# Loading x in five pieces, checking labels on 128 partitions, and converting labels on GpSimd

**Trace summary.** The page is one execution under the profiler, slowest core; times in us unless marked ns, Lnnn a source line. Parts: engine busy times, 40 slices in busy tenths (PEclk is TensorE's granted clock), DMA queues, the critical chain, the costliest instruction groups (busy, mean ns, idle before and its releaser), DMA issues. The chain is left out here.

```text
span 1415.9 us, 21485 instructions
## 1 busy us (share of the span) xinstructions
PE 1091.7 (77%) x7014; PEld 727.3 (51%) x7064; DVE 1070.4 (76%) x1469; ACT 790.5 (56%) x1396; POOL 627.7 (44%) x373
## 2 busy tenths in 40 slices
PE   0367766766767298999999999999978672599995
PEld 0134433433434143555666666665655472488884
DVE  5688988888898622999989989898998983733333
ACT  3755555555455345767777677776766732433333
POOL 4010111111011104988988889898988950000000
PEclk9989899889998799999999999999998776699998
DMA  8389988888987225344352634335133203255551
GB/s 252 136 320 334 328 317 316 309 319 306 362 315 279 97 75 177 100 173 133 113 169 66 201 103 153 129 112 169 55 119 106 75 15 144 72 165 164 165 163 36
DMA packets 66243, 252.84 MB, mean 179 GB/s; under 512 B 8328, under 2 KB 9104, under 8 KB 53200
## 3 DMA queue, kind: packets, MB, share of 16 engines
q1 hardware_dynamic: 48896, 220.55, 46.4%
q10 hardware_dynamic: 17280, 31.46, 5.8%
HBM read 219.88 MB, written 32.11 MB: 178 GB/s over the span
## 5 line engine op out<-in xcount | busy, mean ns | idle before, releaser
L1315 DVE TENSOR_TENSOR_SCAN agg<-ps,state_fast,bx_fast 128x512 f32<-128x512 f32 x320 | 391.6, 1266 | 75.1 <-ACT ps L1247 38.2
L1021 POOL TENSOR_TENSOR bx_fast<-dtu_fast,bbc_fast 128x1024 f32<-128x1024 f32 x160 | 373.7, 2364 | 25.0 <-DVE agg L1315 12.3
L262 ACT ACTIVATE sign_out<-adj 128x2048 bf16<-128x2048 uint32 x100 | 191.0, 1910 | 151.9 <-DVE bits L286 151.6
L1247 ACT ACTIVATE ps<-dts_fast,decay_fast 128x512 f32<-128x512 f32 x320 | 217.9, 686 | 102.1 <-DVE agg L1315 95.1
L295 DVE TENSOR_TENSOR masked<-bits,ps 128x1024 bf16<-128x1024 fp8e4 x200 | 235.6, 1217 | 25.6 <-DVE bits L286 21.5
L333 PE MATMUL ps<-h_halves,masked 128*128 128x257 f16 x1600 | 232.0, 292 | 11.0 <-DVE masked L295 10.2
L1493 PE MATMUL ps<-bits_fast,h_halves 128*128 128x512 fp8e4 x800 | 194.3, 385 | 24.6 <-DVE h_halves L164 24.1
L321 PE MATMUL ps<-y_block,yt 16*128 16x512 bf16 x400 | 82.8, 419 | 165.9 <-DVE masked L295 91.4
L644 PE MATMUL ps<-h_halves,bits_l 128*128 128x257 f16 x1600 | 178.7, 275 | 33.8 <-DVE h_halves L535 33.8
L333 PEld LDWEIGHTS ps<-h_halves,masked 128*128 128x128 bf16 x1600 | 148.3, 103 | 86.8 <-issue 42.5
L644 PEld LDWEIGHTS ps<-h_halves,bits_l 128*128 128x128 fp8e4 x1600 | 156.8, 98 | 55.7 <-DVE h_halves L535 34.1
(11 more groups left out here) (263 smaller groups left out, 1188.8 us busy)
## 6 DMA issues: line engine op xcount, KB each, us to landing
adj<-in_adj SPq DMA_DIRECT2D x100, 1024.0 KB, 6.1
bbc_fast<-b_rows SPq DMA_DIRECT2D x80, 512.0 KB, 4.4
adj_compact<-bits ACTq DMA_DIRECT2D x100, 256.0 KB, 5.5
bits_fast<-adj_compact SPq DMA_DIRECT2D x40, 640.0 KB, 4.5
bits_l<-adj_compact SPq DMA_DIRECT2D x40, 640.0 KB, 4.0
cbc_fast<-b_rows SPq DMA_DIRECT2D x40, 256.0 KB, 4.7
x_cur<-in_x SPq DMA_DIRECT2D x1, 2560.0 KB, 9.3
h_block<-in_L_gnn_h SPq DMA_DIRECT2D x10, 256.0 KB, 5.9
```

The source lines that it names most:

```text
L262: act.activation(junk[:, k % 2, :], adj[:, k % RING, :].bitcast(U32), ACT.Sign, accum_out=m.nz[:, bass.ds(ib * NCH + k, 1)]).then_inc(coun ...
L1021: pool.tensor_tensor(bx[:, n % LAG, :, :], dtu[:, :, :], bbc[:, n // 2 % 4, n % 2, :].unsqueeze(1).to_broadcast([P, 2, W]), ALU.mult).then ...
L1247: act.activation(da[u % 3], dts[:, q, h, :], ACT.Exp, scale=decay[:, h * ST + n:h * ST + n + 1]).then_inc(a_ready, 1)
L1315: dve.tensor_tensor_scan(hs[:, n % LAG, h, :], da[u % 3], bx[:, n % LAG, h, :], state[:, u:u + 1], ALU.mult, ALU.add).then_inc(scan_done, 1)
```

**Timings so far.**

| | before |
|---|---|
| median of 3 runs | 1417.75 us (1417.06 to 1418.38) |
| profiled execution, its own time | 1418.05 us |
| its span in the trace | 1415.9 us |
| mean granted TensorE clock | 0.924 |
| busy, share of the span: PE | 1091.7 us, 77% |
| VectorE (DVE) | 1070.4 us, 76% |
| ScalarE (ACT) | 790.5 us, 56% |
| GpSimd (POOL) | 627.7 us, 44% |
| VectorE busy from 57.3 to 420 us | 321.69 of 362.7 us |
| DMA share, 57.3 to 420 us | 0.88 |

**Task.**

```python
h = jnp.maximum(_layernorm(x, axis=-1), 0.0)
x = x + _L0_gnn_ref(h, adj, L0_gnn_h0, L0_gnn_y)

def _L0_gnn_ref(input, A, h0, y):
    adj = A * (y @ y.T)
    row_l1 = jnp.maximum(jnp.sum(jnp.abs(adj), axis=1, keepdims=True), EPS)
    adj = adj / row_l1
    support = adj @ input
    return (1.0 - AL) * support + AL * h0
```

**Patch.** x is loaded by five transfers of eight tiles, each with a semaphore of its own; `setup` no longer waits for x, and VectorE waits for each piece just ahead of the statistics of its tiles. The label check reads the same 16 x 5120 entries as 128 x 640, and the sum of its result runs over 128 partitions. The conversion of the labels to 16 bits goes from ScalarE (two copies, ahead of its part of the layer norm) to GpSimd (two multiplications by 1.0, ahead of its wait for the normalized tiles).

```diff
-        self.ybad = sb("y_bad", [CLS, 1], FP32)
+        self.ybad = sb("y_bad", [P, 1], FP32)
...
-        yt = ctx.enter_context(nc.sbuf_tensor("yt_chk", [CLS, NP], FP32))
-        junk = ctx.enter_context(nc.sbuf_tensor("y_junk", [CLS, NP], BF16))
+        PER = P // CLS
+        yt = ctx.enter_context(nc.sbuf_tensor("yt_chk", [P, NP // PER], FP32))
+        junk = ctx.enter_context(nc.sbuf_tensor("y_junk", [P, NP // PER], BF16))
...
-            sp.dma_start(yt[:, :], a["L0_gnn_y"]).then_inc(y_in, 16)
+            sp.dma_start(yt[:, :], a["L0_gnn_y"].rearrange("c (q n) -> (c q) n", q=PER)).then_inc(y_in, 16)
             weights.on_sync(sp, a)
-            sp.dma_start(m.x[:, :, :], a["x"].rearrange("p (t d) -> p t d", d=D)).then_inc(x_in, 16)
-            sp.wait_ge(x_in, 16)
+            for g in range(T // GT):
+                at = slice(g * GT, (g + 1) * GT)
+                sp.dma_start(m.x[:, at, :], a["x"].rearrange("p (t d) -> p t d", d=D)[:, at, :]).then_inc(x_in[g], 16)
...
         for t in range(T):
+            if x_in and t % GT == 0:
+                dve.wait_ge(x_in[t // GT], 16)
             last = dve.bn_stats(stats[:, t, :], m.x[:, t, :])
...
         def _(act):
             act.sem_inc(counted, RING)
-            act.wait_ge(y_in, 32)
-            for s in range(2):
-                act.activation(y16[s * G32:s * G32 + CLS, :], yt[s * G32:s * G32 + CLS, :], ACT.Copy).then_inc(y16_ready, 1)
             norm_on_scalar(act)
...
         def _(pool):
             pool.sem_inc(x_step, 4)
+            pool.wait_ge(y_in, 32)
+            for s in range(2):
+                pool.tensor_scalar(y16[s * G32:s * G32 + CLS, :], yt[s * G32:s * G32 + CLS, :], 1.0, None, ALU.mult).then_inc(y16_ready, 1)
             pool.wait_ge(halves_ready, T // GT)
...
-        pe.matmul(m.acc[0][0:1, 0, NB:NB + 1], m.ones[0:CLS, :], m.ybad[:, :], start=True, stop=True).then_inc(summed, 1)
+        pe.matmul(m.acc[0][0:1, 0, NB:NB + 1], m.ones[:, :], m.ybad[:, :], start=True, stop=True).then_inc(summed, 1)
```

More of the change, by code:

```diff
@@ L22 @@
 QT = T // 4
+GT = T // 5
 G32 = 32
@@ L78, in __init__, with setup @@
         self.b_rows = nc.dram_tensor("b_rows", (2, 2 * ST * W), FP32, kind="Internal").ap()
-def setup(nc, m, a, weights):
+def setup(nc, m, a, weights, x_in):
     with ExitStack() as ctx:
         sem = lambda name: ctx.enter_context(nc.semaphore(name))
-        yt = ctx.enter_context(nc.sbuf_tensor("yt_chk", [CLS, NP], FP32))
-        junk = ctx.enter_context(nc.sbuf_tensor("y_junk", [CLS, NP], BF16))
-        x_in, y_in, zeroed, made, bad = sem("x_in"), sem("y_in"), sem("zeroed"), sem("made"), sem("bad")
+        PER = P // CLS
+        yt = ctx.enter_context(nc.sbuf_tensor("yt_chk", [P, NP // PER], FP32))
+        junk = ctx.enter_context(nc.sbuf_tensor("y_junk", [P, NP // PER], BF16))
+        y_in, zeroed, made, bad = sem("y_in"), sem("zeroed"), sem("made"), sem("bad")
         block = ctx.enter_context(nc.Block())
@@ L128, in rsqrt_newton, with layernorm @@
     link(dve.tensor_tensor(out, tmp, y0, ALU.mult))
-GT = T // 5
-def layernorm(nc, ctx, m, tag, halves):
+def layernorm(nc, ctx, m, tag, halves, x_in=None):
     sem = lambda name: ctx.enter_context(nc.semaphore(f"{name}_{tag}"))
@@ L195, in _, with aggregate_masked @@
             on_scalar(act)
-def aggregate_masked(nc, m, a):
+def aggregate_masked(nc, m, a, x_in):
     KC = CH * W
@@ L222, in aggregate_masked @@
         h0_in, r_step, x_step = sem("h0_in"), sem("r_step"), sem("x_step")
-        norm_on_vector, norm_on_scalar, halves_ready = layernorm(nc, ctx, m, "l0", halves=True)
+        norm_on_vector, norm_on_scalar, halves_ready = layernorm(nc, ctx, m, "l0", halves=True, x_in=x_in)
         chunks_of = a["adj"]
@@ L2196, in binary_path @@
         weights = MambaWeights(nc, ctx, "fast")
-        setup(nc, m, a, weights)
-        aggregate_masked(nc, m, a)
+        x_in = [ctx.enter_context(nc.semaphore(f"x_in{g}")) for g in range(T // GT)]
+        setup(nc, m, a, weights, x_in)
+        aggregate_masked(nc, m, a, x_in)
         mamba(nc, m, a, weights, "fast", True)
```

**Outcome.** New time over old: 1.009, so slower.

The changed kernel took 1430.61 us (median of 4, 1428.41 to 1433.36) against 1418.07 us for the kernel before (median of 4): ratio 1.009, 95% interval 1.0075 to 1.0104. It is slower by 12.5 us, or 0.9%.

What follows compares the result with a forecast made beforehand. The prediction took one serial path before the masked stage as the bound, its shift reaching the end almost whole. About 10 us removed, less waiting for GpSimd's conversions, left 6.5 us: 1411 us, range 1405 to 1426.

Steps and rivals of the forecast that it cites:

- setup would end near 14 us and the statistics start near 15: Opening: with x no longer awaited, setup ends near 14 instead of 18.5 us, VectorE's statistics start near 15 instead of 19.70.
- The label check, forecast at 0.7 us: VectorE's label check in the opening: 5.60 us falls to an eighth, estimate 0.7 us, freeing the GpSimd selection behind it.
- some 10 us of the opening were to be had: Serial path before the masked stage: removals together about 10 us, normalization could start near 30 instead of 39.87 us.
- some 5 us for ScalarE's conversion: Opening: removing ScalarE's 8.96 us label conversion, ended at 35.57 with variances ready at 30.5, saves about 5 us of path.
- the two engines exclude each other: VectorE and GpSimd: a 128-element VectorE multiply took 2.09 us beside a GpSimd selection of 2.01 us.
- the Newton steps might wait for both conversions: VectorE before normalization: Newton steps, due at 28.5 us, may wait for both GpSimd conversions, which end near 32.
- each conversion takes 5 us, at the rate of GpSimd's selection: GpSimd's two label conversions of 5,120 elements: 5 us each, at the selection's 2,048 elements in 2.01 us.
- the sum: Opening: of about 10 us removed, 6.5 remain after the conversions; normalization starts near 33 us, time 1411 us.
- The labels, put at 22 us: Opening: the labels land near 22 us, and GpSimd's conversions start then.
- the two might overlap, because they lie on different partitions: GpSimd's two conversions: a case between the other two, in which they overlap, giving 1414 us.
- The prediction's slower case: GpSimd conversions of 14 us each, one after the other, end near 50; normalization starts near 51 us, time 1429 us.

**Why the prediction was wrong.**

The main cause of the measured outcome: the two GpSimd label conversions take 13.1 us each, one after the other, from 24.1 to 50.5 us, and VectorE's small variance and Newton instructions, which stand between the statistics and the normalization, are held beside them: the variance for 11.84 us by the first, a Newton multiply for 9.63 us and the step after next for 1.45 us by the second. Normalization starts at 51.01 instead of 39.87 us, and these 11.1 us reach the end: 1430.6 against 1418.1 us. With the conversion alone moved to GpSimd in the kernel before, normalization started at 53.2 us and the time was 1433.1 us, against 1422.4 for the kernel before timed beside it (ratio 1.007, 95% interval 1.0043 to 1.0097); with it alone put back on ScalarE in the changed kernel, normalization started at 38.4 us and the time was 1416.0 us (ratio 0.9968, interval 0.9952 to 0.9984).

- *That setup would end near 14 us and the statistics start near 15* was right: 14.04 us for the next transfer, 14.82 for the statistics, whose duration stayed at 7.83 us, so the pieces of x came in time. The label check, forecast at 0.7 us, has a record of 2.53 us that began beside a GpSimd selection running until 5.80 us; in the kernel with the conversion on VectorE it began 0.3 us ahead of that selection and took 0.83 us.
- *That some 10 us of the opening were to be had* was right. With the conversion on VectorE, behind its last Newton step, normalization started at 28.45 us, 11.4 us before the 39.87 of the kernel before, and the time was 1408.9 against 1422.4 us (ratio 0.9893, interval 0.9865 to 0.9922). How they divide, some 5 us for ScalarE's conversion and the rest for the earlier statistics, is not shown: with the conversion left on ScalarE the rest brought 1.5 us, and no run takes the conversion off ScalarE alone.
- *That the two engines exclude each other* holds for some instructions only. VectorE's 40 aggregations of the statistics ran wholly beside a conversion in 2.74 us, the same as without one, and the variance and Newton instructions with an operand in PSUM took 0.20 us.
- *That the Newton steps might wait for both conversions* was right, and incomplete: the variances wait for the first one too (11.84 us for an instruction that takes 0.18 alone). That wait put the first Newton multiply at 39.16 us, inside the second conversion; what it would have met without it, no run shows.
- *That each conversion takes 5 us, at the rate of GpSimd's selection* is the step that failed. The term measured 13.1 us each, 26.4 us in all, where 10 us had been put into the sum. The labels, put at 22 us, came at 24.11. With these two terms exchanged the sum is sound: conversions until 50.5, normalization at 51 and 1429 us. The selection does about 1 ns an element (2.01 us for 2048), but it is another operation. A row of the same operation should have made the likeliest case, and the range, which ended at 1426 us, should have held it.
- *That the two might overlap, because they lie on different partitions*, did not happen: the second started at 37.3 us, when the first ended.

The prediction's slower case, 14 us each and 1429 us, was drawn from a GpSimd multiply by a constant of 1.49 us for 512 elements per partition, 2.9 ns an element. It called that the one multiply of its kind, but the trace of before holds ten, and it is among the shortest of them (duration in ns, least/median/most):

```profile
L356 POOL TENSOR_SCALAR h_block<-h_block x10: 1490/2096/2533, 84.2 to 456.2; 128x512 f32<-128x512 f32 x10
```

At 2.9 ns an element 5120 take 14.9 us, not 14; measured were 2.6 ns. That this case came so near is in part luck: shorter conversions made up for later labels.

That the operands' memory decides which of these instructions wait, and not GpSimd's activity as such or the adjacency transfers of the same stretch, is shown by the run in which the same conversions ran at the same time but every variance and Newton instruction had its result or one of two inputs in PSUM, the memory of TensorE's results: these took 0.20 us each, normalization started at 28.99 us instead of 51.01, and the next instructions with all operands in SBUF took 5.71 us (a cast) and 12.29 us (a subtraction). That kernel took 1418.3 us, in a single run.

The Trainium skill, page "SBUF — State Buffer", section "Who interferes with whom", says that VectorE and GpSimd share one pair of SBUF ports as an exclusive lock, for VectorE instructions in a two-port mode or with two SBUF inputs. The traces agree on which instructions are held: the multiplies and the subtraction with two SBUF inputs were, the aggregations with one were not. The variance and the cast, with one input, were held too, which fits a two-port mode, but no trace shows the mode of an instruction. They differ on when these are let go: the page has the lock last for the whole instruction, while the multiply with two SBUF inputs was through at 48.79 us, although the second conversion's record ends near 50.5, and another such multiply right behind it took 0.20 us.

The 12.5 us between the medians and the 11.1 us of the later start need no further cause: from the first comparison to the end, the six profiled executions took 1357.0 to 1360.4 us (span less the start of that instruction: 1358.2 before, 1360.4 after), with no order by what was changed in the opening. The three that took 1360.4 us had a mean granted TensorE clock of 0.915 to 0.921 over the whole span, the three below 0.923 to 0.925.

**What to carry to other kernels.**

Price an operation by rows of the same operation on the same engine; another operation of that engine was off by a factor of 2.6 here. Before giving an idle GpSimd a long instruction, list the VectorE instructions that will run beside it, with their operation and where their operands lie: here the shortest waited for most of it, while others ran on, and the profile showed the wait as VectorE busy time. A conversion that nothing needs for 15 us can go where an engine has gaps: 5.66 us of casts on VectorE beside the normalization cost nothing that the trace shows: the first comparison came 17.8 us behind the start of normalization with them and without.

**What the hardware showed beyond expectation.**

- GpSimd's multiply by a constant took 13.12 to 13.16 us for 5120 elements on 16 partitions, from 32 to 16 bits; VectorE's cast of the same tile took 2.81 us (5.66 for two in a row), ScalarE's copy 4.47 (8.96 for two).
- A held VectorE multiply with two SBUF inputs was let go 1.9 us before the end of the GpSimd record that held it, in each case: multiply begun near 48.6 us and conversion ended 50.47 in the changed kernel, 50.76 and 52.63 with the conversion alone moved (start and duration of the rows, less 0.20 us for the multiply itself). The VectorE operation with one input behind it, from SBUF to SBUF, was held for the rest: 1.45 us, in both. GpSimd's records are rough, but this operation ended at 50.50 and 52.68 us, close to their ends.
- Asked for earlier, the labels took longer: 10.1 us from the request at 14.04 to the conversion's start at 24.11, against 7.7 (18.91 to 26.61) before. With the conversion on ScalarE in the changed kernel it was 11.3 us (13.90 to 25.15). The pieces of x are requested from 8.15 us on, on the same queue; whether they hold the labels up, no run shows.
